# Opening norm taken pair by pair between weight products, and layer 3's first entry loaded in quarters

**Profiler page.** How to read it: one execution, slowest core, us unless ns; L and a number is a source line. 1 busy time by engine, 2 the same in 40 slices (tenths; PEclk the granted TensorE clock), 3 DMA queues, 4 the chain that set the end, 5 groups by cost and what they waited for, 6 DMA issues and landing times. The chain is left out here.

```text
span 2192.4 us, 34145 instructions
## 1 busy us (share of the span) xinstructions
PE 1950.0 (89%) x12579; PEld 1497.1 (68%) x12579; DVE 1184.6 (54%) x2356; ACT 926.1 (42%) x1887; POOL 535.3 (24%) x957
## 2 busy tenths in 40 slices
PE   5995996786789799999999899799898899999997
PEld 4673885565656556666666588555687688888897
DVE  4774223537666288888888644467434543223232
ACT  4221001324546488888888533233322332222232
POOL 0012322340124322222222233301223122221222
PEclk9998996599999899999999999899999899999999
DMA  3004552012004954444431210300000445555684
GB/s 100 1 1 135 172 152 53 27 26 28 1 1 129 251 113 97 97 97 97 95 74 37 78 56 1 70 3 1 16 0 1 167 143 158 179 181 156 193 282 160
DMA packets 169668, 198.94 MB, mean 91 GB/s; under 512 B 43627, under 2 KB 139906, under 8 KB 163360
## 3 DMA queue, kind: packets, MB, share of 16 engines
q1 hardware_dynamic: 157840, 183.67, 28.7%
q0 software_dynamic: 10944, 13.03, 3.2%
q10 hardware_dynamic: 720, 0.07, 0.0%
HBM read 162.45 MB, written 36.70 MB: 91 GB/s over the span
## 5 line engine op out<-in xcount | busy, mean ns | idle before, releaser
L3046 DVE TENSOR_REDUCE l3s_mx<-banks 128x1 f32<-128x1024 f32 x256 | 308.3, 1215 | 27.2 <-PE banks L2942 26.6
L1295 PE MATMUL banks<-l3f_xrt,l3f_w 128*128 128x256 f32 (+1 forms) x1536 | 275.5, 340 | 1.5 <-issue 1.5
L2942 PE MATMUL banks<-l_stack 128*128 128x512 bf16 x1024 | 263.7, 382 | 7.6 <-PEq L44 7.1
L1295 PEld LDWEIGHTS banks<-l3f_xrt,l3f_w 128*128 128x128 f32 x1536 | 248.1, 191 | 26.9 <-issue 1.7
L1580 DVE TENSOR_SCALAR l3f_sg<-banks 128x256 f32<-128x256 f32 (+1 forms) x192 | 71.9, 374 | 280.1 <-PE banks L1295 280.1
L1362 ACT ACTIVATE l3f_sg<-l3f_sg 128x256 f32<-128x256 f32 (+1 forms) x192 | 72.3, 376 | 201.8 <-DVE l3f_sg L1580 201.8
L3037 ACT ACTIVATE x_features<-banks,l3s_mx 128x1024 f32<-128x1024 f32 x128 | 142.5, 1113 | 25.5 <-DVE l3s_mx L3046 24.4
L2942 PEld LDWEIGHTS banks<-l_stack 128*128 128x128 bf16 x1024 | 100.5, 98 | 76.4 <-issue 12.1
L3037 ACT ACTIVATE xn_tokens<-banks,l3s_mx 128x1024 f32<-128x1024 f32 x128 | 142.4, 1113 | 19.2 <-DVE l3s_mx L3046 19.1
L1308 PE MATMUL banks<-l3f_w,l3f_ht 128*128 128x256 f32 x624 | 138.5, 379 | 0.0
L2958 PE MATMUL banks<-ident,xn_tokens 128*128 128x128 f32 x832 | 120.4, 277 | 17.3 <-DVE l_shared L3009 9.9
(11 more groups left out here) (552 smaller groups left out, 3543.6 us busy)
## 6 DMA issues: line engine op xcount, KB each, us to landing
l3f_w<-in_L_ffn_gate_up_w_dram SPq DMA_DIRECT2D x24, 2048.0 KB, 8.5
l3f_w<-in_L_ffn_down_w_dram SPq DMA_DIRECT2D x24, 1024.0 KB, 7.6
l0f_w<-in_L_ffn_W_dram SPq DMA_DIRECT2D x16, 1024.0 KB, 7.1
l_stack<-l_q_part SPq DMA_DIRECT2D x64, 256.0 KB, 6.4
l_stack<-l_k_part SPq DMA_DIRECT2D x64, 256.0 KB, 12.3
l_q_part<-l_stack SPq DMA_DIRECT2D x24, 256.0 KB, 3.0
l_k_part<-l_stack SPq DMA_DIRECT2D x24, 256.0 KB, 3.8
l_values<-l_shared SPq DMA_DIRECT2D x16, 256.0 KB, 3.7
```

The costliest lines, as they stand in the source:

```text
L1295: last = nc.tensor.matmul(ps[:, f % 4, h * PAIR:h * PAIR + size(t)], w1_sb[:, p, dc, h * FF + f * P:h * FF + (f + 1) * P], xrt[:, p, dc, 0 ...
L2942: last = nc.tensor.matmul(ps[:, 2 * (v % SCORES) + h, :], stack[p][0][s][:, r, si * P:(si + 1) * P], stack[p][1][s][:, r, h * 512:(h + 1) ...
L3046: nc.vector.tensor_reduce(mx[:, v % RING:v % RING + 1], ps[:, 2 * (v % SCORES):2 * (v % SCORES) + 2, :].rearrange("p a n -> p (a n)"), AX_ ...
```

**Timings so far.**

| what | value |
|---|---|
| median of 3 runs | 2195.11 us |
| profiled execution, its span | 2194.08 us, 2192.4 us |
| TensorE, VectorE, ScalarE, GpSimd busy | 89%, 54%, 42%, 24% |
| granted TensorE clock, mean | 0.947 |
| transfers in the first 20 us | 273 GB/s, 0.83 of the 16 engines' time |
| VectorE idle ahead of the blocks of the folding | 15.7 us |
| entry 0's loads on SyncE's queue | 718.60 to 726.53 us |
| ScalarE waiting for stores in layer 3's projection | 15.1 us, of it 14.8 in one wait |
| TensorE waiting for the barrier ahead of layer 3's attention | 7.1 us |

**Task.**

```python
def _layernorm(x, axis=-1, eps=1e-05):
    m = jnp.mean(x, axis=axis, keepdims=True)
    v = jnp.var(x, axis=axis, keepdims=True)
    return (x - m) / jnp.sqrt(v + eps)
...
# layer 0's attention on the normalised x (16 heads of 64)
qh = (q @ Wq).reshape(B, N, NUM_HEADS, HEAD_DIM).transpose(0, 2, 1, 3)
kh = (kv @ Wk).reshape(B, M, NUM_HEADS, HEAD_DIM).transpose(0, 2, 1, 3)
vh = (kv @ Wv).reshape(B, M, NUM_HEADS, HEAD_DIM).transpose(0, 2, 1, 3)
scores = jnp.einsum('bhnd,bhmd->bhnm', qh, kh) * scale
...
return out @ Wo + bo
...
# layer 3's self attention (16 heads of 32)
q = jnp.einsum('bsc,hcd->bhsd', xn, wq)
k = jnp.einsum('btc,hcd->bhtd', yn, wk)
v = jnp.einsum('btc,hcd->bhtd', yn, wv)
a = jax.nn.softmax(jnp.einsum('bhsd,bhtd->bhst', q, k) * D ** (-0.5), axis=-1)
```

**Patch.** In the opening, Wq, Wk, Wv, Wo and the bias are fetched ahead of x. The norm of x goes through the kernel's pairwise helper (measure on VectorE, inverse root on GpSimd, normalise on VectorE, transpose on TensorE, copy on ScalarE, one PSUM bank): each pair's steps stand between the folding's chunks, and the transposes of the last three pairs behind it. In layer 3, entry 0's 17 loads are split in four and put behind the stores of pairs 3, 4, 5 and 6; the stores of pair 7 are issued at the head of the next stage, values first.

```diff
+                    fetch(sp, plan)
                     before["sync"](sp)
-                    fetch(sp, plan)
...
                 keys_values(0)
+                if opens:
+                    before["tensor_context"](pe)
                 for n, (c, lhs, rhs, cols, _) in enumerate(folds):
                     if n % per_chunk == 0:
                         if c + 1 < chunks:
                             keys_values(c + 1)
+                        if opens and c >= 3:
+                            before["turn"](pe, c - 3)
                         pe.wait_ge(blocks_made, c + 1)
...
                 pe.wait_ge(fold_stored, len(folds))
+                if opens:
+                    for j in range(chunks - 3, PAIRS):
+                        before["turn"](pe, j)
+                    pe.wait_ge(before["stored"], PAIRS)
...
                     last.then_inc(blocks_made, 1)
+                    if opens and c >= 1:
+                        before["measure"](dve, c - 1)
+                    if opens and c >= 2:
+                        before["normalise"](dve, c - 2)
...
-                for k in range(PAIRS):
+                for k in range(PAIRS - 1):
                     sp.wait_ge(low_made, 2 * BANKS * (k + 1))
+                    send_operands(sp, scratch, parts, sent, k)
                     sp.wait_ge(v_stored, 2 * (k + 1))
+                    send_values(sp, scratch, vs, sent, k)
-                    if k == PAIRS // B - 1:
+                    if k == half - 1:
                         for q in range(2):
-                            sp.wait_ge(sent[q], total[q])
-                        load_entry(sp, scratch, entry, 0, 0)
+                            sp.wait_ge(sent[q], sent_after(half, q))
+                    if k >= half - 1:
+                        load_entry(sp, scratch, entry, 0, 0, (k - half + 1,))
...
             def _(sp):
+                send_values(sp, scratch, vs, sent, PAIRS - 1)
+                send_operands(sp, scratch, parts, sent, PAIRS - 1)
                 for p in range(2):
-                    sp.wait_ge(sent[p], sent_total[p])
+                    sp.wait_ge(sent[p], sent_after(PAIRS, p))
                 load_entry(sp, scratch, entry, 1, 1)
```

More of the change, by code:

```diff
@@ L235, in opening @@
     gates_made = sem("gates_made")
-    x_normalised, x_turned, x_stored = sem("x_normalised"), sem("x_turned"), sem("x_stored")
     c_in, c_norm = sb("c_in", [P, KD]), sb("c_norm", [P, KD])
@@ L239, in opening @@
     c_gb, g_in = sb("c_gb", [P, 2]), sb("g_in", [P, 8])
-    stats, mv = sb("stats", [P, TILES, 6]), sb("mv", [P, TILES, 2])
-    h, t, rs = sb("h", [P, TILES]), sb("t", [P, TILES]), sb("rs", [P, TILES])
+    x_measure, x_root, x_normalise, x_turn, x_store, x_stored = layer_norm(core, ctx, sem, "open_norm")
     def sync(sp):
@@ L256, in scalar, with scalar_context @@
         nc.scalar.activation(core["gate_ffn"][:, :], g_in[:, 4:8], ACT.Tanh).then_inc(gates_made, 1)
+        act.wait_ge(ctx_turned, 1)
+        nc.scalar.activation(core["ctx_t"][:, :], ps[:, 6, 0:P], ACT.Copy).then_inc(ctx_stored, 1)
+    def scalar_context(act):
         act.wait_ge(ctx_turned, 2)
-        nc.scalar.activation(core["ctx_t"][:, :], ps[:, 0, 0:P], ACT.Copy)
-        nc.scalar.activation(core["ctx_norm_t"][:, :], ps[:, 1, 0:P], ACT.Identity,
+        nc.scalar.activation(core["ctx_norm_t"][:, :], ps[:, 7, 0:P], ACT.Identity,
                              bias=c_gb[:, 1:2], scale=c_gb[:, 0:1]).then_inc(ctx_stored, 1)
[L261 to L264, removed]
     def gpsimd(pool):
@@ L280, in vector, with measure, normalise @@
                                 ALU.subtract, ALU.mult).then_inc(ctx_normalised, 1)
[L281 to L293, removed]
+    def measure(dve, j):
+        dve.wait_ge(x_in[j], 16)
+        x_measure(dve, j, tiles_of(core["x"]))
+    def normalise(dve, j):
+        x_normalise(dve, j, tiles_of(core["x"]), tiles_of(core["xn"]))
     def tensor(pe):
@@ L297, in tensor, with tensor_context, turn, store @@
         pe.wait_ge(small_in, 80)
-        nc.tensor.transpose(ps[:, 0, 0:P], c_in[:, :], core["ident"][:, :]).then_inc(ctx_turned, 1)
+        nc.tensor.transpose(ps[:, 6, 0:P], c_in[:, :], core["ident"][:, :]).then_inc(ctx_turned, 1)
+    def tensor_context(pe):
         pe.wait_ge(ctx_normalised, 1)
[L300 to L313, removed]
+        nc.tensor.transpose(ps[:, 7, 0:P], c_norm[:, :], core["ident"][:, :]).then_inc(ctx_turned, 1)
+    def turn(pe, j):
+        pe.wait_ge(ctx_stored, 2)
+        x_turn(pe, j, tiles_of(core["xn"]), bank=6)
+    def store(act, j):
+        x_store(act, j, [(core["xt"], None, None)], bank=6)
+    return {"sync": sync, "scalar": scalar, "scalar_context": scalar_context, "gpsimd": gpsimd, "vector": vector,
+            "measure": measure, "root": x_root, "normalise": normalise, "tensor": tensor, "tensor_context": tensor_context,
+            "turn": turn, "store": store, "stored": x_stored, "ctx_stored": ctx_stored, "gates_made": gates_made}
 def stage_attention(core, a, name, width, scale, plan, following, source, out_tile, gate, bias,
@@ L420, in _ @@
                                             base=-KEYS, pattern=[[0, 1]], channel_multiplier=1).then_inc(mask_made, 1)
+                if opens:
+                    for j in range(PAIRS):
+                        before["root"](pool, j)
                 if bias:
@@ L444, in _ @@
                 pe.wait_ge(w_stored, len(turns))
+                if opens:
+                    pe.wait_ge(before["ctx_stored"], 1)
                 def keys_values(c):
@@ L545, in _ @@
                 store_kv(0)
+                if opens:
+                    before["scalar_context"](act)
                 for n, (c, _, _, cols, dst) in enumerate(folds):
@@ L548, in _ @@
                         store_kv(c + 1)
+                    if opens and n % per_chunk == 0 and c >= 3:
+                        before["store"](act, c - 3)
                     act.wait_ge(fold_ready, n + 1)
                     nc.scalar.activation(dst, ps[:, 2 + n % 4, 0:cols], ACT.Copy).then_inc(fold_stored, 1)
+                if opens:
+                    for j in range(chunks - 3, PAIRS):
+                        before["store"](act, j)
                 for i in range(TILES + TURN):
@@ L578, in _ @@
                     nc.vector.tensor_copy(bias_row[:, 0:1], bias_row[:, 0:1]).then_inc(bias_made, 1)
-                elif bias:
+                elif bias and not opens:
                     nc.vector.tensor_scalar(bias_row[:, :], bias_row[:, :], gate, None, ALU.mult).then_inc(bias_made, 1)
@@ L595, in _ @@
                     last.then_inc(blocks_made, 1)
+                    if opens and c >= 1:
+                        before["measure"](dve, c - 1)
+                    if opens and c >= 2:
+                        before["normalise"](dve, c - 2)
+                if opens:
+                    for j in range(chunks - 2, PAIRS):
+                        if j + 1 < PAIRS:
+                            before["measure"](dve, j + 1)
+                        before["normalise"](dve, j)
+                    dve.wait_ge(before["gates_made"], 1)
+                    nc.vector.tensor_scalar(bias_row[:, :], bias_row[:, :], gate, None, ALU.mult).then_inc(bias_made, 1)
                 if narrow:
@@ L2620, in place_entries, with operand_homes, send_operands, send_values @@
     return [nc.alloc_semaphore("l3_loaded0"), nc.alloc_semaphore("l3_loaded1")], stack, values
-def load_entry(sp, scratch, entry, n, p):
+def operand_homes(entry, shared):
+    places = [entry[1][1][kind][n][:, 2 * h:2 * h + 2, :].rearrange("p r n -> p (r n)").rearrange("p (m n) -> p m n", n=512)
+              for kind in range(2) for n in range(2) for h in range(2)]
+    rest = shared[:, 1, 0:2].rearrange("p r c n -> p (r c n)").rearrange("p (m n) -> p m n", n=512)
+    vs = shared[:, 1, 2:4].rearrange("p r c n -> p (r c n)").rearrange("p (k u n) -> p k u n", k=2, u=2)
+    return [places[0:3], places[3:6]], rest, vs
+def send_operands(sp, scratch, parts, sent, k):
+    q_k_parts, _, _ = scratch
+    banks = L3_HEADS * L3_WIDTH // PAIR
+    first_entry, p, at = k // (PAIRS // B) * GROUPS, k % 2, (k % (PAIRS // B)) * PAIR
+    for kind in range(2):
+        for m in range(3):
+            sp.dma_start(q_k_parts[kind][m][first_entry:first_entry + GROUPS, :, at:at + PAIR].rearrange("g p n -> p g n"),
+                         parts[p][m][:, kind * banks:(kind + 1) * banks, :].rearrange(
+                             "p m (g n) -> p (m g) n", n=PAIR)).then_inc(sent[p], 16)
+def send_values(sp, scratch, vs, sent, k):
+    _, v_scratch, _ = scratch
+    first_entry, p, at = k // (PAIRS // B) * GROUPS, k % 2, (k % (PAIRS // B)) * PAIR
+    for u in range(2):
+        sp.dma_start(v_scratch[first_entry:first_entry + GROUPS, :, at // P + u, :].rearrange("g p n -> p g n"),
+                     vs[:, p, u, :].rearrange("p (g n) -> p g n", n=P)).then_inc(sent[p], 16)
+def sent_after(k, q):
```

(37 more changed lines are left out.)

**Outcome.** Change in run time: -0.78%.

The changed kernel takes 2179.64 us, median of 4 runs (2177.88 to 2184.30), against 2195.07 us before; the ratio is 0.9922 (0.9909 to 0.9935). It is faster by 15.4 us in the medians. The profiled execution took 2179.62 us, with a span of 2177.9 us.

What follows compares the result with a forecast made beforehand. The prediction took TensorE to be held by waits, for x's norm in the opening and for stores and entry 0's loads in layer 3. 2195.1 - 5.6 (opening) - 12.7 (layer 3) = 2176.8; predicted 2177 us, range 2169 to 2186.

Steps and rivals of the forecast that it cites:

- where folding would start: Opening: with weights fetched ahead of x they land near 14 us, so folding starts 15 us earlier than 29.28.
- what the norm gives back: Opening: five pairs' transposes inside folding cost 4 us, three behind it through a single bank 5.7 us; first score 45.8.
- VectorE's work would fit in: Opening: VectorE's extra work for the norm should mostly fit in its idle time between blocks.
- when the last pair (pair 7) is ready: Layer 3's projection: pairs come every 10.8 us, so pair 7 is ready to send at 752.1 us instead of 761.69.
- its stores leave the path: Layer 3: the 7.0 us from pair 7 ready to first score, mostly issue of its eight stores; start could fall to 753.6.
- predicted strongest way to the other side: Quarter loads delay stores, ScalarE waits some 4 us in four pairs, VectorE falls behind in the opening; time about 2196 us.
- when the last of entry 0 lands: Layer 3: last quarter and values, 1.5 MB, issued after pair 6's stores; TensorE waits until about 756, gaining 12.7 us, not 15.

**Why the prediction was right, and which of its terms missed.**

**The main cause, in two parts.** The kernel became faster because two stretches in which TensorE stood waiting were cut. In the opening, layer 0's first score moved from 52.12 to 44.77 us, as the first weight transpose waits for the weights (14.18 us) and no longer for the norm of all of x (29.28 us). In layer 3, the time from the projection's first transpose to the attention's first score fell from 106.51 to 97.88 us, as two things went: ScalarE's 14.77 us wait for stores queued behind a whole entry's load, and the issue of the last pair's stores ahead of the barrier. (An entry is one of the attention's eight blocks of operands; entry 0, the first, is now loaded in quarters between the pairs' stores.) The sum, 7.35 + 8.63 = 16.0 us, answers to the 15.4 us measured, though in part by chance: in the traces 2.9 us are lost between the two stretches and 1.3 come back behind them, for 14.5 us of span. With the opening's part alone the kernel's ratio was 0.9969, with entry 0's loads in quarters alone 0.9972 and with the last pair's stores moved alone 0.9968.

**How close the sum came is in part luck.** The forecast of 2176.8 us was a gain of 5.6 us in the opening and 12.7 in layer 3. The opening gave 1.8 us more than that and layer 3 gave 4.1 less, so two errors partly cancel.

**Right: where folding would start.** Folding is the products of layer 0's weights with keys and values, ahead of the scores. The prediction put the weights' landing at 14 us and the start 15 us earlier; it was 14.18 and 15.1. The match is closer than its working: 3.1 of 5.5 MB are 11.3 of the 20 us, and no row was given for the rest. With the norm between the products but x fetched first again, the start was at 19.24 and the first score at 49.84. So the order of the two fetches is worth 5.1 us of the 7.35.

**Sized too high: what the norm gives back.** The prediction took 4 us for the five pairs' transposes between products, 0.8 each, and 5.7 for the three behind them. The folding, from the first weight transpose to the end of the last product, grew from 22.4 to 26.0 us, 3.6 more, but only 2.2 of it are those transposes: a pair's four take 0.44 us (37.76 to 38.20). Another 1.3 the prediction did not have. From the first weight transpose to the first product of keys pass 4.46 us (14.18 to 18.64); before it was 3.18 (29.28 to 32.46, as this row shows):

```profile
32.46 1.16 PE L450 MATMUL banks<-ctx_t,l0a_weights 128*128 128x128 f32 x8 [0.69 <-ACT l0a_wq_t L538]
```

The 16 weight transposes, now TensorE's first work after standing still, take 3.77 us. Before, 32 transposes of x ran ahead of them, and of these the first 24 took 5.25 us and the other 8 only 1.15. So a slow start was there before as well, and has moved into the folding. The profile gives a granted clock of 1.00 (2.4 GHz) for both, so why the first transposes are slow stays open. The tail grew from 0.47 to 4.63 us, 4.2 more: a pair in one bank costs 1.3 to 1.4 us, not 1.9. Hence 7.35 us and not 5.6. That VectorE's work would fit in held: TensorE's wait for its blocks stayed at 1.0 us.

**Right: when the last pair (pair 7) is ready, and that its stores leave the path.** Without ScalarE's wait the pairs keep their beat. Pair 7 is ready 89.0 us after the projection's first transpose, where the prediction's 752.1 us means 89.9 and before it was 99.5. The barrier is passed 2.2 us after that; the last stores no longer stand before it. The predicted strongest way to the other side, stores delayed past their double buffer, did not come: in the projection after, ScalarE waits for no transfer at all.

**Missed: when the last of entry 0 lands.** The prediction had TensorE wait until 756 us on the old trace's scale, a point for which it gave no working, for a gain of 12.7 us in layer 3. The projection started 4.43 us earlier than in the old trace, so the wait lasted until 755.63 + 4.43 = 760.1 on that scale, and the gain was 8.6. What was mis-sized is the time that the queue needs. With a quarter of 1 MB between the 2 MB of each pair's stores, the transfer engines are full through pairs 4 to 7, as the table by stretch of the changed kernel shows (length, busy time of TensorE, weight loads, VectorE, ScalarE and GpSimd, then granted clock, share of the transfer engines' time, GB/s; the view can count a little over 1):

```profile
704.50:715.30 10.80, 10.80 (x46) 8.01 (x45) 7.50 (x13) 7.39 (x16) 5.97 (x7) 1.00 0.68 198
715.30:726.10 10.80, 10.80 (x46) 8.01 (x45) 4.95 (x11) 7.39 (x16) 5.50 (x6) 1.00 1.09 290
726.10:736.40 10.30, 10.30 (x42) 7.56 (x41) 2.77 (x4) 6.88 (x15) 4.58 (x4) 1.00 1.11 297
736.40:746.70 10.30, 10.26 (x40) 7.20 (x38) 2.77 (x4) 5.61 (x10) 4.55 (x4) 1.00 1.10 298
746.70:755.60 8.90, 0.00 (x0) 0.13 (x2) 0.00 (x0) 1.88 (x2) 0.03 (x1) 0.63 1.07 275
```

Before the quarters come, a pair's eight stores take 5.9 to 6.4 us to issue and the share is 0.68. With them the engines' whole time is taken, at 290 to 298 GB/s, and pair 6's stores take 8.9 us to issue (736.42 to 745.30). The last 1.5 MB are issued behind them, and 8 to 10 us pass until they have landed, while TensorE stands still. The Trainium skill, in "DMA: Bandwidth & Descriptors", section "Queues, rings and completion order", says that a sequencer's transfers go to one row of rings and that each engine takes its descriptors in ring order. The traces agree: with the last loads put ahead of pair 6's stores, the loads were there in time, and the stores were late instead (12.6 us to issue, until 755.8).

That the loads are what held the start is shown by the kernel that put all of entry 0 ahead of pair 6's stores: layer 3 took 92.74 us, 5.1 less, and the wait for the loads was gone. (In the whole time this is not clear of noise: 2179.30 us, against 2181.37 for the changed kernel on the same chip.) So the two halves of layer 3's change overlap at the loads. The quarters alone gave 7.0 us and the moved stores alone 5.6, 12.6 in all; together they gave 8.6, and 13.8 where the loads no longer set the start. The prediction saw that the loads would set the start, and put their end 4.1 us too early.

**Noise, not the change: the 2.7 us lost on the way.** From the adapter stage (layer 1) to layer 3's projection the changed kernel's trace took 246.2 us, against 243.5 before. No instruction there changed. A second trace of the changed kernel took 240.4. The table by stretch of the changed kernel's two traces, from the adapter stage's start (columns as above), first trace:

```profile
411.54:431.54 20.00, 15.44 (x58) 12.35 (x59) 4.49 (x24) 3.69 (x8) 9.54 (x19) 0.50 0.23 73
431.54:441.54 10.00, 8.58 (x32) 5.61 (x30) 0.34 (x1) 3.15 (x10) 3.22 (x4) 0.83 0.04 13
```

Second trace:

```profile
416.38:436.38 20.00, 15.13 (x64) 12.12 (x64) 4.68 (x24) 4.40 (x10) 9.54 (x19) 0.56 0.24 73
436.38:446.38 10.00, 8.60 (x36) 6.24 (x37) 1.18 (x2) 3.63 (x11) 4.46 (x6) 1.00 0.05 13
```

The granted clock comes up from 0.50 (1.2 GHz) to 1.00 (2.4 GHz) later in the first trace than in the second. TensorE was about as busy in both, for 15.4 and 15.1 of the first 20 us, and the adapter stage lasts 67.2 us in one and 64.0 in the other. With the old opening it lasted 64.0, 66.9 and 69.5 us in three traces, so its length is not the new opening's doing. The Trainium skill, in "TensorE: Matmul & The Clock Gate", Part 1, says that the number of matmuls at the lower clock varies between runs of one kernel. The two traces agree: the mean clock of the first 20 us is 0.50 and 0.56, of the next 10 us 0.83 and 1.00.

**What to carry to other kernels.**

When a load is moved off a path by cutting it in pieces between other transfers, look at the transfer engines' share of time in that stretch first: pieces that fill it up can move part of the wait to whoever needs the last piece (8.6 us were won here where 12.7 were forecast). Two cuts that end behind the same transfers do not add up; ask of each what the path would wait for next. When work is rearranged so that another set of loads is needed first, put these loads first too: the order was worth 5.1 of the opening's 7.35 us.

**What the runs showed of the hardware that was not expected.**

In some traces of the new opening the clock falls where in none of the old one it did. In two of five executions with the norm between the products, TensorE's granted clock was below 1.00 (2.4 GHz) in the first 10 us of layer 0's scores, 0.83 and 0.75, right after the tail in which TensorE waits 0.7 to 0.8 us between short groups of transposes. From the first score to the next stage these took 140.2 and 141.9 us, the other three 138.5 to 138.6, and all three with the old opening 138.9. So up to 3.3 us of the opening's gain went again in an execution. Eight traces are too few to show that the new opening causes it.

Issue on SyncE's queue was slower where the transfer engines were full. Three of a pair's 256 KB stores take 1.5 us to issue where the engines' share of time is 0.67, and 8.7 us behind a whole entry's load, where it is 0.99, as this row of the kernel before shows (start, length of the issue):

```profile
726.57 8.66 SPq L2705 DMA_DIRECT2D l_q_part<-l_stack  x3
```

The stretch from the adapter stage to layer 3's projection took between 240.4 and 251.6 us over eight traces in which its instructions were the same. Its length goes with its mean granted clock, 0.92 in the shortest and 0.88 in the longest. A difference of 5 us in this kernel can be read from stage lengths in the traces, where layer 3 repeated within 0.9 us for each kernel seen more than once, and hardly from a few times of the whole.
